# Scores of a sliding window over 192 keys for each half tile, with one weighing step per tile

## The edit

Each half tile of 64 queries now has its own band of 192 keys. Probabilities take 192 columns for each head in place of 256. Scores are computed in pieces of 64 features x 64 queries, against 64, 128 or 192 keys, so laid out that the middle block of 128 columns of a pair of heads holds the keys that only one half sees. Three blocks of a pair of heads are turned, not four. The four weighing steps become one: first the products over 128 keys for all heads, then those over 64 keys in 64x64 pieces; the result lies in two banks, `o0` and `o1`. v is stored with its halves swapped between slots, in two copies, and a new step on SyncE's queue, `cross`, copies half of its heads to the other 64 partitions in two transfers a tile. The first row of the next tile in `xs2` gets a semaphore of its own. The mask has seven loads in place of one, the rows of `wo` are loaded in another order of heads, and two constants move to other tiles of memory. All five orders of steps and the table of banks are written anew (not shown); the fillers are the same.

```diff
+UNIT = WINDOW // 2
+BAND = 3 * UNIT
+PARTS = 2
+SEEN = WINDOW + P // PARTS
...
-WEIGH = [f"weigh{p}" for p in range(PAIRS)]
+WEIGH = ["weigh"]
...
-        probs, turned = (sb(name, [P, PAIRS * 4 * WINDOW]) for name in ("probs", "turned"))
-        pr, pT = ([whole[:, k * 4 * WINDOW:(k + 1) * 4 * WINDOW].rearrange("p (a t) -> p a t", a=4) for k in range(PAIRS)]
-                  for whole in (probs, turned))
+        probs, turned = (sb(name, [P, PAIRS * 2 * BAND]) for name in ("probs", "turned"))
+        pr = [probs[:, k * 2 * BAND:(k + 1) * 2 * BAND].rearrange("p (e t) -> p e t", e=2) for k in range(PAIRS)]
+        pT = [turned[:, k * 2 * BAND:(k + 1) * 2 * BAND].rearrange("p (a t) -> p a t", a=3) for k in range(PAIRS)]
...
+        vcross = sb("vcross", [P, 2, 2, P])
...
-        MASK = sb("MASK", [P, 3, WINDOW])
+        MASK = sb("MASK", [P, 2, WINDOW + BAND])
...
+            def cross(tile):
+
+                after(sp, done["keep_v"], tile)
+                after_last(sp, tile, 1, WEIGH, weighed)
+                low, high = vring[:, tile.n % 3], vring[:, (tile.n + 1) % 3]
+                for to, src, k in ((slice(0, UNIT), low[UNIT:P], 0), (slice(UNIT, P), high[0:UNIT], 1)):
+                    sp.dma_start(vcross[to, tile.n % 2], src.rearrange("p (g k t) -> p g k t", g=2, k=2)[:, :, k]).then_inc(v_crossed, 16)
...
-                follows = X[tile.t][P - 1:P, P:D] if tile.t < TILES - 1 else ZERO[P - 1:P]
-                sp.dma_start(xs2[(tile.n + 1) % 3][0:1], follows).then_inc(sig, 16)
+                if tile.n < DEPTH * TILES - 1:
+                    follows = X[tile.t][P - 1:P, P:D] if tile.t < TILES - 1 else ZERO[P - 1:P]
+                    if tile.n > 1:
+                        sp.wait_ge(row_loaded[tile.n % 2], 16 * (tile.n // 2))
+                    sp.dma_start(xs2[(tile.n + 1) % 3][0:1], follows).then_inc(row_loaded[tile.n % 2], 16)
...
+                first = key_slot(tile) * P
                 for g in range(2):
                     for k in range(2):
-                        for part in range(P // ROWS):
-                            for e in range(2):
-                                rows = slice(e * LD, (e + 1) * LD)
-                                queries = slice(part * ROWS, (part + 1) * ROWS)
-                                first = key_slot(tile) * P + part * ROWS
-                                keys = kring[rows, 2 * g + k].rearrange("p o t -> p (o t)")[:, first:first + P + ROWS]
-                                at = k * 2 * WINDOW + part * ROWS
-                                mm = nc.tensor.matmul(held(tile, f"sim{2 * g + e}")[queries, at:at + P + ROWS], qT[rows, 2 * g + k, queries],
-                                                      keys, start=True, stop=True)
+                        for part in range(PARTS):
+                            seen = slice(first + part * P // PARTS, first + part * P // PARTS + SEEN)
+                            lo, hi = seen.start, seen.stop
+                            early = 2 * part < PARTS
+                            if early == (k == 1):
+                                pieces = [(lo, hi)]
+                            elif early:
+                                pieces = [(lo, first + UNIT), (first + UNIT, hi)]
+                            else:
+                                pieces = [(lo, first + BAND), (first + BAND, hi)]
+                            for lo, hi in pieces:
+                                at = 2 * k * P + lo - first - UNIT
+                                if early and lo < first + UNIT:
+                                    at = P + k * UNIT + lo - first
+                                if not early and lo >= first + BAND:
+                                    at = P + k * UNIT + lo - first - BAND
+                                for e in range(2):
+                                    rows, queries = slice(e * LD, (e + 1) * LD), slice(part * P // PARTS, (part + 1) * P // PARTS)
+                                    keys = kring[rows, 2 * g + k].rearrange("p o t -> p (o t)")
+                                    mm = nc.tensor.matmul(held(tile, f"sim{2 * g + e}")[queries, at:at + hi - lo], qT[rows, 2 * g + k, queries],
+                                                          keys[:, lo:hi], start=True, stop=True)
                 mm.then_inc(filled["sim3"], 1)
 
             def turn_p(p, tile):
                 after(pe, done[f"share{p}"], tile)
-                turn(tile, f"p{p}", [pr[p][:, a] for a in range(4)]).then_inc(filled[f"p{p}"], 1)
-
-            def weigh(p, tile):
-                first = f"weigh{p}" == FIRST_WEIGH[tile.n]
-                if first:
-                    claim(pe, tile, "o")
-                after(pe, done[f"keep_p{p}"], tile)
+                turn(tile, f"p{p}", [probs[:, at:at + P] for at in (2 * p * BAND + P, 2 * p * BAND, 2 * p * BAND + 2 * P)]).then_inc(filled[f"p{p}"], 1)
+
+            def weigh(tile):
+
+                def to(p, k):
+                    at = (p + k) % 2
+                    return held(tile, f"o{k}")[at * LD:(at + 1) * LD, p // 2 * P:(p // 2 + 1) * P]
+
+                for k in range(2):
+                    claim(pe, tile, f"o{k}")
                 after(pe, done["keep_v"], tile)
-                for kb in range(2):
-                    slot = (tile.n + 2 + kb) % 3
+                for p in range(PAIRS):
+                    after(pe, done[f"keep_p{p}"], tile)
                     for k, h in enumerate(heads_of(p)):
-                        mm = nc.tensor.matmul(held(tile, "o")[k * LD:(k + 1) * LD, p * P:(p + 1) * P], vring[:, slot, h * LD:(h + 1) * LD],
-                                              pT[p][:, 2 * k + kb], start=(first and kb == 0), stop=(kb == 1), skip_group_check=True)
-                mm.then_inc(done[f"weigh{p}"], 1)
+                        nc.tensor.matmul(to(p, k), vring[:, tile.n % 3, h * LD:(h + 1) * LD], pT[p][:, 1 + k], start=(p < 2), stop=False,
+                                         skip_group_check=True)
+                pe.wait_ge(v_crossed, 32 * (tile.n + 1))
+                for p in range(PAIRS):
+                    for half in range(2):
+                        for k, h in enumerate(heads_of(p)):
+                            rows, queries = slice(k * LD, (k + 1) * LD), slice(half * UNIT, (half + 1) * UNIT)
+                            if k == half:
+                                values_of = vcross[rows, (tile.n + 1 + half) % 2, h // PAIRS, h % 2 * LD:(h % 2 + 1) * LD]
+                            else:
+                                values_of = vring[rows, (tile.n + (2, 1)[half]) % 3, h * LD:(h + 1) * LD]
+                            mm = nc.tensor.matmul(to(p, k)[:, queries], values_of, pT[p][rows, 0, queries], start=False,
+                                                  stop=(half == 1), skip_group_check=True)
+                mm.then_inc(done["weigh"], 1)
...
             def keep_v(tile):
                 after(act, filled["v"], tile)
-                after_last(tile, 2, WEIGH, weighed)
-                copy(vring[:, tile.n % 3], held(tile, "v")[:]).then_inc(done["keep_v"], 1)
+                after_last(act, tile, 2, WEIGH, weighed)
+                copy(vring[0:UNIT, (tile.n + 1) % 3], held(tile, "v")[UNIT:P])
+                copy(vring[UNIT:P, tile.n % 3], held(tile, "v")[0:UNIT]).then_inc(done["keep_v"], 1)
...
             def probs(b, tile):
                 after(act, done[f"max{b}"], tile)
                 for k, h in enumerate(heads_of(b)):
-                    rows = flat(pr[b][:, 2 * k:2 * k + 2])
+                    rows = pr[b][:, k]
...
             def keep_p(p, tile):
                 after(act, filled[f"p{p}"], tile)
-                after(act, done[f"weigh{p}"], tile, back=1)
+                after(act, done["weigh"], tile, back=1)
                 if tile.n == 0:
                     act.wait_ge(done["a_keep_rows"], 1)
-                copy(flat(pT[p]), held(tile, f"p{p}")[:]).then_inc(done[f"keep_p{p}"], 1)
-
-            def share(p, tile):
-                after(act, done[f"invert{p}"], tile)
-                for k, h in enumerate(heads_of(p)):
-                    rows = flat(pr[p][:, 2 * k:2 * k + 2])
-                    ins = nc.scalar.activation(rows, rows, ACT.Copy, scale=share_of[:, h:h + 1])
-                ins.then_inc(done[f"share{p}"], 1)
+                copy(flat(pT[p]), held(tile, f"p{p}")[:, 0:3 * P]).then_inc(done[f"keep_p{p}"], 1)
...
             def keep_o(tile):
-                after_last(tile, 0, WEIGH, weighed)
+                after_last(act, tile, 0, WEIGH, weighed)
                 after(act, filled["wo"], tile, back=1)
-                copy(flat(oT[0]), held(tile, "o")[:]).then_inc(done["keep_o"], 1)
+                for k in range(2):
+                    ins = copy(flat(oT[0][:, k * HALF_PAIRS:(k + 1) * HALF_PAIRS]), held(tile, f"o{k}")[:, 0:HALF_PAIRS * P])
+                ins.then_inc(done["keep_o"], 1)
...
```

(96 more changed lines are left out.)

## The computation

```python
def local_attention(q, k, v):                 # b, h, n, 64
    bq = q.reshape(b, h, w, 128, d) * 8.0     # windows of 128 queries
    bk, bv = look_around(k), look_around(v)   # the window before and this one: 256 keys
    sim = einsum('bhwid,bhwjd->bhwij', bq, bk)
    mask = (i < j) | (i > j + 128) | (j == -1)
    attn = softmax(where(mask, -max, sim), axis=-1)
    return einsum('bhwij,bhwjd->bhwid', attn, bv)

def layer(x):                                 # two of them
    q, k, v = split(shift_token(x) @ wqkv, 3) # shift_token: second half of the features from the row before
    q, k = rotary_xpos(l2norm(q) * qs, l2norm(k) * ks)
    x = x + local_attention(q, k, v) @ wo
    h = layernorm(shift_token(x)) * lg + lb
    a, g = split(h @ w1 + b1, 2)
    return x + (a * gelu(g)) @ w2 + b2
```

## Where the time went without the edit

| | before |
|---|---|
| time, median of 3 runs | 403.93 us |
| profiled execution, its own time | 403.29 us |
| its span on the slowest core (cores 397.2 to 401.5) | 401.5 us |
| TensorE busy | 381.0 us, 95% |
| TensorE weight loads busy | 323.0 us, 80% |
| VectorE busy | 308.2 us, 77% |
| GpSimd busy | 292.0 us, 73% |
| ScalarE busy | 275.6 us, 69% |
| chain that ended last, by engine | PE 59%, DVE 18%, DMA 8%, issue 5%, SP's queue 4%, ACT 3%, POOL 2% |

### Profiler output for the unedited kernel

The page is one execution under the profiler, slowest core; times in us unless marked ns, Lnnn a source line. Parts: engine busy times, 40 slices in busy tenths (PEclk is TensorE's granted clock), DMA queues, the critical chain, the costliest instruction groups (busy, mean ns, idle before and its releaser), DMA issues.

```text
span 401.5 us, 10601 instructions; the slowest of 8 cores (397.2 to 401.5 us)
## 1 busy us (share of the span) xinstructions
PE 381.0 (95%) x4092; PEld 323.0 (80%) x4092; DVE 308.2 (77%) x997; ACT 275.6 (69%) x704; POOL 292.0 (73%) x293
## 2 busy tenths in 40 slices
PE   8598999999999999999999989999889999999897
PEld 4354776768787888989997988889769979899896
DVE  4259999999999887987586477998568897785534
ACT  2145546777777669998794777957677878786442
POOL 4015688798999498899739558899878988578520
PEclk9999999999999999999999999999999999999999
DMA  7962110202022004002100112202000000000001
GB/s 151 257 173 77 54 55 3 53 2 71 8 74 82 2 2 138 33 2 60 55 9 9 41 26 68 69 2 80 10 8 2 8 2 0 24 9 20 22 28 39
DMA packets 15667, 18.35 MB, mean 46 GB/s; under 512 B 4072, under 2 KB 11776, under 8 KB 15360
## 3 DMA queue, kind: packets, MB, share of 16 engines
q1 hardware_dynamic: 15616, 17.67, 15.8%
HBM read 15.57 MB, written 1.05 MB: 41 GB/s over the span
## 4 chain that ended last, share of the span: by engine, by line
PE 59%; DVE 18%; DMA 8%; issue 5%; SPq 4%; ACT 3%; POOL 2%; ACTq 0%; DVEq 0%; POOLq 0%
PE bank L604 14%; PE bank L819 12%; PE bank L611 10%; PE bank L793 6%; PE bank L833 4%; PE bank L776 3%; PE bank L596 3%; DMA xs<-X 3%; DMA sm<-in_blockdiag 3%; DVE sm L1168 2%; SPq L574 2%; PE bank L695 1%; SPq L491 1%; DMA staged<-in_w 1%; DVE probs L1252 1%
## 5 line engine op out<-in xcount | busy, mean ns | idle before, releaser
L1423 POOL TENSOR_TENSOR probs<-probs,share_of 128x512 f32<-128x512 f32 x64 | 67.2, 1062 | 28.8 <-DVE share_of L1262 28.8
L981 ACT ACTIVATE probs<-probs,negmax 128x256 f32<-128x256 f32 x128 | 63.5, 501 | 9.6 <-DVE negmax L1252 9.5
L1410 POOL TENSOR_TENSOR rnorm<-clamped,HALF 128x8 f32<-128x8 f32 x32 | 54.2, 1696 | 4.3 <-DVE clamped L1239 3.9
L819 PE MATMUL bank<-zT_high,W_high 128*128 128x256 f32 x176 | 50.7, 288 | 1.2 <-DVE turned L1270 1.1
L819 PE MATMUL bank<-zT_low,W_high 128*128 128x256 f32 x176 | 49.8, 283 | 0.0
L819 PE MATMUL bank<-zT_high,W_low 128*128 128x256 f32 x176 | 49.8, 283 | 0.0
L604 PE MATMUL bank<-WKQV_high,xT_high 128*128 128x512 f32 x96 | 41.6, 434 | 2.2 <-DVE negmax L1252 2.2
L1252 DVE CUSTOM_DVE_ANT_0 probs<-bank,MASK 128x256 f32<-128x256 f32 x112 | 41.3, 420 | 1.4 <-issue 1.3
L604 PE MATMUL bank<-WKQV_high,xT_low 128*128 128x512 f32 x96 | 37.9, 394 | 0.0
L604 PE MATMUL bank<-WKQV_low,xT_high 128*128 128x512 f32 x96 | 37.8, 394 | 0.0
L611 PE MATMUL bank<-IDENT,probs 128*128 128x128 f32 x256 | 37.3, 276 | 0.2 <-POOL probs L1423 0.2
(11 more groups left out here) (176 smaller groups left out, 1157.8 us busy)
## 6 DMA issues: line engine op xcount, KB each, us to landing
staged<-in_w SPq DMA_DIRECT2D x6, 640.0 KB
staged<-in_wqkv SPq DMA_DIRECT2D x6, 512.0 KB
ROT<-in_rotary SPq DMA_DIRECT2D x2, 1024.0 KB, 9.2
X<-in_x SPq DMA_DIRECT2D x8, 128.0 KB, 4.8
staged<-in_wo SPq DMA_DIRECT2D x8, 128.0 KB
out_x<-X SPq DMA_DIRECT2D x8, 128.0 KB, 1.7
xs<-X SPq DMA_DIRECT2D x16, 56.0 KB, 1.9
WA<-in_waT SPq DMA_DIRECT2D x1, 512.0 KB, 7.4
```

Source lines behind the costliest of these rows:

```text
L819: mm = nc.tensor.matmul(held(pair, key)[:, k * 2 * P:(k + 1) * 2 * P], W1[a][:, c, at:at + P], zT[b][:, c], start=(c == 0 and i == 0), sto ...
L981: ins = nc.scalar.activation(rows, rows, ACT.Exp, scale=-1.0, bias=negmax[:, h:h + 1], accum_out=den[:, h:h + 1])
L1410: G.tensor_tensor(rnorm[q][:], clamped[q][:], HALF[:].to_broadcast((P, LH)), ALU.pow).then_inc(done[f"root_{key}"], 1)
L1423: G.tensor_tensor(probs, probs, share_of[:, h:h + 3:2].unsqueeze(2).to_broadcast((P, 2, 2 * WINDOW)), ALU.mult).then_inc(done[f"share{b}"], 1)
```

## Forecast, written ahead of the run

The prediction took TensorE to bound the middle of the kernel. About 9 us net from TensorE, 1 from other engines and 1 from the statistics' wait, less 2 for v transfers and new order, gave 395 us, range 387 to 405.

## Measured

The kernel now needs 2.6% less time.

| | before | after |
|---|---|---|
| time, median | 402.69 us (402.65 to 403.93, 3 runs) | 392.45 us (392.14 to 393.47, 4 runs) |
| ratio to before, 95% interval | | 0.974 (0.9709 to 0.9771) |
| profiled execution, its own time | 403.29 us | 393.47 us |
| its span, slowest core | 401.5 us | 390.9 us |
| TensorE busy / rest of the span | 381.0 / 20.5 us | 376.3 / 14.3 us (the page, of a core with a span of 390.6 us) |

The kernel is 2.6% faster. A further run of the kernel before took 441.66 us in a slower state of the chip; the median of 403.93 us given for it ahead counts that run, while the times and ratios from here on are of runs outside that state. From the page of after: the engines' busy time, the chain that ended last by engine, and the groups that answer to the earlier trace rows.

What follows compares the result with a forecast made beforehand.

Steps and rivals of the forecast that it cites:

- the sum: Forecast total: TensorE about 9 us saved, other engines 1, statistics' wait 1, 2 given back; 395 us predicted.
- A microsecond taken from TensorE is nearly a microsecond of the end: Mid-kernel, TensorE sets the pace, busy 99.81 of 100 us, so its net saving of about 9 us reaches the end.
- The sizes of TensorE's work: Over sixteen tiles: turns save 7.4 us, weighing saves 5, scores lose 3; TensorE nets about 9 us.
- The fear: Scores and weighing: half pieces run only two abreast, ending near 422 us; slower by over 2% was given 0.10.
- The row's signal: Statistics on VectorE no longer wait for the next tile's row: 1 us gained.
- The new order: All engines in a wholly new order, together with new transfers of v between weighings: 2 us given back.
- The 1 us for shorter instructions of GpSimd, VectorE and ScalarE: Shares, row maximum and exp shrink by up to a quarter; these engines were not the limit, so only 1 us.
- The price on ScalarE: ScalarE pays for the shorter instructions with v copied in two halves; no separate size given.

## Looking back

### Why the range held the time, and why most terms of the sum were wrong

The time fell from 402.7 to 392.45 us, by 2.6%. **The main cause is a wait, not work.** The statistics ahead of the feed-forward, on VectorE, waited for three transfers, the last of which carries a row that only the next tile needs. Giving that row a signal of its own, an edit that also drops one transfer at the very end, took the old kernel from 403.4 to 396.7 us (ratio 0.984). The new order of steps and banks alone took it from 403.1 to 398.0 us (0.985), both together from 403.4 to 394.9 us (0.981): they overlap, since 6.7 and 5.1 give 8.4 and not 11.8. By the ratios that is 1.9 of the 2.6%, three quarters of the gain. In all three kernels TensorE is as busy as before (381.2 to 381.9 us against 381.0), and it is its idle time that shrinks, from 20.5 to 13.2, 13.9 and 11.9 us. VectorE's waits for the shifted rows fell from 16.4 to 6.7, 7.9 and 1.8 us, so the new order shortens in part the waits that the signal shortens; how much of its 5.1 us comes from them is not shown. The bands, with the scores, turns, weighing, v copies and transfers that hang on them, bring the last 2.5 to 2.7 us, and only as the difference of two kernels whose intervals just meet (0.977 to 0.9846, 0.9709 to 0.9771).

That the sum came out at 395 us, near the time, is luck: it gave far too much to TensorE's work and far too little to the signal and the order, and the errors cancelled. Point by point:

- **"A microsecond taken from TensorE is nearly a microsecond of the end" is the step that failed.** It rested on TensorE being busy 99.8 of 100 us in the middle, and gave the new work about 9 us. With one turn in four left out of the old kernel, 7.4 us of TensorE's work, the time stayed at 403.3 us (ratio 1.0002, 0.998 to 1.0025); put back into the new kernel, the same 7.4 us cost 1.6. Two readings misled. The matmul bars overlap (0.276 us long, 0.116 apart), so short pauses can count as busy: leaving out 7.4 us lowered the busy time by 3.6. And the window from 100 to 200 us averaged GpSimd to 89% and VectorE to 86%, while from 80 to 120 us they are busy 38.3 and 39.2 of 40. With less work TensorE's weight loads waited 2.9 us for GpSimd's shares in place of 1.0; where the rest of the 7.4 us went is not shown.
- **The sizes of TensorE's work** were forecast at -7.4 us for the turns, -5 for weighing, +3 for scores. In the trace of after, at one place, weighing takes 1.69 us a tile against 1.90 and scores 1.53 against 1.25, over sixteen tiles an estimated -3.4 and +4.5 us. So TensorE's work fell by some 6 us and not 9. The fear was that the pieces, because two of the array's quarters take turns before the other two follow, would run only two abreast, for 422 us. The pieces do arrive in such an order, and yet the scores' 48 records (two for each product; the forecast called records instructions) took 1.5 us a tile and not 3.0. The weighing's 64x64 pieces took 0.67 us, between the 0.50 of four abreast and the 0.99 of two.
- **The row's signal was put at 1 us** as lying off the limit. Alone it was worth 6.7. Its wait showed in the trace of before as 16.4 us of VectorE's idle time, and the chain that ended last ran through the row's transfer, 3.46 us at one place. What was missed is that VectorE works in order: row maxima stand behind the statistics, exp waits for the maxima, and TensorE stood 2.15 us at one place for them. The normalised rows that TensorE turns come from the statistics too; its waits for them fell from 3.7 to 1.6 us with the signal.
- **The new order was put at 2 us lost, together with the new transfers of v.** The order alone, without these transfers, gained 5.1.
- **The 1 us for shorter instructions of GpSimd, VectorE and ScalarE** was not measured apart.
- **The price on ScalarE**, v copied in two halves, was seen: 9.6 us of copies became 19.0, and its total stayed level at 276 us since exp and the copies of turned blocks shrank. TensorE waited for the transfers of v between two weighings 0.3 us in all. But ScalarE's share of the chain that ended last rose from 3 to 17% (9% with the new order and the old work), so the copies may have cost time; no run tried them apart.

The Trainium skill, DMA: Bandwidth & Descriptors, Why a DMA increments its semaphore by 16 and not by 1, advises one semaphore for each slot in flight, not one for a stream, because a count that two of them share can pass before the first has landed. No run here shows that failure. What the runs show is the price in time: with a count shared by three transfers whose readers differ, a reader waits for data that it does not read, 16.4 us in all against 6.7.

What stays open: how the bands' 2.7 us divide between TensorE (the turn put back costs 1.6, in a kernel where all else is new) and the shorter instructions of GpSimd, VectorE and ScalarE was not tried apart. The bands and the new weighing in the old order were not tried either: their result needs two banks, and no choice of the second bank was found for the old order. The two kernels with old work and the own signal also have fewer weighing signals, so that the copies of two pairs of heads wait for a later weighing. That was not tried by itself; it can only lengthen these copies' waits, apart from the increments that it saves. And putting the row back on the shared signal in the new kernel, where the weighing signal stays, took it back to 395.9 us (ratio 0.9835, 0.9766 to 0.9904).

### What to carry to other kernels

Before pricing work on the fullest engine, look at short windows for a second one that is as full, and try what the work is worth by leaving a slice of it out: here 7.4 us less were worth nothing in the old kernel. An idle wait on an engine that is "not the limit" is a cost of everything that stands behind it in that engine's order; check what each wait on a transfer really needs, and split a semaphore whose transfers have different readers. Gains from waits and from order overlap, so measure them alone and together before adding them.

### What the runs showed of the hardware that was not expected

- Scores in 64x64 pieces get nearly as much done in a microsecond as in 64x32 pieces: 48 records of on average 128 columns take 1.53 us (0.032 each), against 64 of 160 columns in 1.25 us (0.020 each). A larger piece does twice the work a column, which makes the rate of work 2% lower.
- A copy by ScalarE of 64 partitions x 512 columns takes 593 ns, one of 128 x 512 took 597: half the partitions save nothing.
- The transfer of one row of 0.5 KB is no faster than the others: a median of 1.8 us from issue to landing, against 1.9 for 56 KB; at 286.82 us in the trace of before it took 3.46 us, and it was only issued 1.5 us after the first of the three.
